# A two-layer graph network on one core: casts and the residual's addition move from the engines to DMA

**Profile.** How to read it: one execution, slowest core, us unless ns; L and a number is a source line. 1 busy time by engine, 2 the same in 40 slices (tenths; PEclk the granted TensorE clock), 3 DMA queues, 4 the chain that set the end, 5 groups by cost and what they waited for, 6 DMA issues and landing times.

```text
span 888.4 us, 26591 instructions
## 1 busy us (share of the span) xinstructions
PE 820.1 (92%) x10273; PEld 656.4 (74%) x10273; DVE 720.9 (81%) x1367; ACT 696.0 (78%) x987; POOL 154.5 (17%) x221
## 2 busy tenths in 40 slices
PE   3998899999999999719999989999899999899996
PEld 3444455555555555309999989999899999899996
DVE  3897687878787877549889898888998889989885
ACT  2676566666666666259999998999999999989993
POOL 0111354546464645100000000000000000000000
PEclk9999999999999999959999999999999999999999
DMA  7346777787878788250041011041101410111011
GB/s 218 101 156 217 277 262 297 286 311 285 315 283 321 277 315 245 51 127 3 24 94 48 0 47 48 10 84 48 47 0 47 95 48 0 47 48 48 0 24 35
DMA packets 74873, 115.30 MB, mean 130 GB/s; under 512 B 55552, under 2 KB 57472, under 8 KB 66656
## 3 DMA queue, kind: packets, MB, share of 16 engines
q1 hardware_dynamic: 63344, 93.14, 31.9%
q0 software_dynamic: 7376, 20.85, 7.4%
q10 hardware_dynamic: 4128, 1.05, 0.6%
HBM read 98.17 MB, written 16.85 MB: 129 GB/s over the span
## 4 chain that ended last, share of the span: by engine, by line
PE 49%; DVE 5%; issue 1%; ACT 1%; DMA 0%; DVEq 0%; ACTq 0%
PE acc L936 49%; DVE sgn L1075 2%; DVE pos L1083 1%; DVE sgn L1065 1%; DVE val L1109 1%; DMA srow<-s_scratch 0%; ACT sgn L986 0%; DVE vtmp L1101 0%; DVE total L1116 0%; DVE yout L1147 0%; DVE ey L1142 0%; DVE total L1121 0%; DVE yout L1134 0%; ACT val L996 0%; ACT ey L1009 0%
## 5 line engine op out<-in xcount | busy, mean ns | idle before, releaser
L986 ACT ACTIVATE sgn<-srow,rbias 128x1024 int8<-128x1024 f32 x384 | 404.7, 1167 | 3.5 <-DMA srow<-s_scratch 2.5
L936 PE MATMUL acc<-val,sgn 128*128 128x130 f16 x4096 | 257.0, 220 | 22.1 <-DVE val L1109 14.7
L936 PEld LDWEIGHTS acc<-val,sgn 128*128 128x128 fp8e4 x4096 | 240.7, 97 | 23.3 <-issue 22.8
L936 PE MATMUL acc<-val,pos 128*128 128x130 f16 x4096 | 253.8, 219 | 2.0 <-DVE pos L1083 2.0
L936 PEld LDWEIGHTS acc<-val,pos 128*128 128x128 fp8e4 x4096 | 238.3, 97 | 2.4 <-issue 2.4
L430 PE MATMUL ps_a<-g,mT 128*128 128x512 f16 x1024 | 236.2, 385 | 2.5 <-DVE mT L696 2.5
L1075 DVE SCALAR_TENSOR_TENSOR sgn<-sgn,mask 128x1024 int32<-128x1024 int32 x128 | 156.4, 1222 | 44.5 <-ACT sgn L986 43.9
L430 PEld LDWEIGHTS ps_a<-g,mT 128*128 128x128 fp8e4 x1024 | 101.4, 99 | 113.5 <-issue 9.1
L533 ACT ACTIVATE junk<-bits 128x2048 uint8<-128x2048 uint8 x64 | 122.2, 1910 | 68.2 <-DVE bits L685 63.4
L1065 DVE TENSOR_SCALAR sgn<-srow,rbias 128x1024 uint8<-128x1024 f32 x128 | 96.0, 750 | 3.0 <-DMA srow<-s_scratch 3.0
L1083 DVE TENSOR_SCALAR pos<-sgn 128x1024 int32<-128x1024 int32 x128 | 87.9, 687 | 9.1 <-PE acc L936 9.1
(11 more groups left out here) (104 smaller groups left out, 613.8 us busy)
## 6 DMA issues: line engine op xcount, KB each, us to landing
stage<-in_adj SPq DMA_DIRECT2D x64, 1024.0 KB, 6.1
srow<-s_scratch SPq DMA_DIRECT2D x16, 512.0 KB, 4.5
mask<-in_x SPq DMA_DIRECT2D x16, 256.0 KB, 2.7
own_scratch<-mask POOLq DMA_DIRECT2D x16, 256.0 KB, 3.0
xt<-in_x POOLq DMA_DIRECT2D x32, 128.0 KB, 3.0
own<-own_scratch POOLq DMA_DIRECT2D x32, 128.0 KB, 5.5
x_scratch<-x POOLq DMA_DIRECT2D x32, 128.0 KB, 2.1
x1s<-x_scratch SPq DMA_DIRECT2D x16, 256.0 KB, 3.4
```

Of the source, the lines that this page charges most:

```text
L936: last = nc.tensor.matmul(acc[j][:, br * VBLK:(br + 1) * VBLK], bytes_of(ring[:, k % size, j * (P // 2):(j + 1) * (P // 2)])[:, b, :], val ...
L986: nc.scalar.activation(sign_bytes(sgn, k, b), srow[:, gr % 2, :], ACT.Sign, bias=rbias[:, 0, gr // NS, 2 * k + b:2 * k + b + 1]).then_inc( ...
```

**Old kernel.**

- median of three runs (lowest, highest): 894.61 us (885.39, 895.58)
- the profiled execution's own time: 890.09 us
- its span in the trace: 888.4 us
- TensorE matmuls busy: 820.1 us, 92%
- VectorE busy: 720.9 us, 81%
- ScalarE busy: 696.0 us, 78%
- GpSimd busy: 154.5 us, 17%
- granted TensorE clock, mean: 0.977

**Reference program.**

```python
h = relu(layernorm(x))
x = x + relu(concat(h @ W_self + b_self, mean_nb(h) @ W_nb + b_nb) @ W_comb + b_comb)   # x1
h = relu(layernorm(x))
Wh = (h @ W).reshape(n, 4, 64)
e = leaky_relu(sl[:, :, None] + sr.T[None, :, :], 0.2)      # sl, sr: Wh with a_l, a_r
alpha = softmax(where(adj + eye > 0, e, -inf), axis=2)      # one for each head
x = x + elu(einsum('nhm,mhd->nhd', alpha, Wh).reshape(n, 256))
```

**Change tried.** The first layer stores x1 - 1 (it is formed there already) in the rows of the output instead of a scratch tensor. The second layer's results are stored by GpSimd with a DMA that adds them to what the output holds, in place of a load of x1, an addition on VectorE and a plain store by SyncE. The values carry + 1 (in the scale of 256), so that the mean that attention takes is one higher, y + 1; the ELU plus 1 is then `min(max(y + 1, 1), exp(y + 1 - 1))`, one operation instead of two. The casts of heads two to four are done by DMAs from GpSimd that convert float32 to float16; ScalarE keeps those of head one. GpSimd issues the casts where their products are made, and one group's store at the end of the next group.

```diff
-    x1_d = nc.dram_tensor("x1_scratch", (NT, P, D), F32, kind="Internal").ap()
+    x1_t = out.rearrange("(k p e) d -> k e p d", p=P, e=2)
...
-                pool.dma_start(x1_d[bass.ds(k * 2 + e, 1)].rearrange("o p d -> p (o d)"), x1[:, e, :]
+                pool.dma_start(x1_t[bass.ds(k, 1), e].rearrange("o p d -> p (o d)"), x1[:, e, :]
                                ).then_inc(x1_out[e], 16)
...
-                nc.scalar.activation(wh[:, e, :], ps_w[:, 0:D], ACT.Copy, scale=VSCALE / WSCALE).then_inc(wh_ready, 1)
+                nc.scalar.activation(wh[:, e, :], ps_w[:, 0:D], ACT.Copy, scale=VSCALE / WSCALE,
+                                     bias=VSCALE).then_inc(wh_ready, 1)
...
-            def load_x1(gr):
-                if gr:
-                    sp.wait_ge(y_ready, gr)
-                sp.dma_start(x1s[:, :, :], x1_v[gr % NS, gr // NS]).then_inc(x1_in, 16)
...
-            def store(gr):
-                sp.wait_ge(y_ready, gr + 1)
-                for e in range(2):
-                    sp.dma_start(out_v[gr % NS, gr // NS, e],
-                                 y[:, :, :].rearrange("p (k e) d -> p e k d", e=2)[:, e]).then_inc(stored, 16)
...
         @block.gpsimd
         def _(pool):
             nc.gpsimd.memset(whx[:, :, DK:DV], VSCALE).then_inc(ones_set, 1)
+            nc.gpsimd.memset(minus_one[:, :], -1.0).then_inc(ones_set, 1)
...
+            def cast(h, c):
+
+                wait_pair(pool, h * NS - 1, CH // 2 * (c + 1) - 1)
+                for br in range(2):
+                    pool.wait_ge(tmp_ready, (h * NCH + c) * 2 + br + 1)
+                    pool.dma_start(val[:, 2 * CH * c:2 * CH * (c + 1), br * VBLK:br * VBLK + DV], vtmp[:, br]
+                                   ).then_inc(hi_in[br], 16)
+
+            def store(gr):
+
+                pool.wait_ge(y_ready, gr + 1)
+                for e in range(2):
+                    pool.dma_start(out_v[gr % NS, gr // NS, e],
+                                   y[:, :, :].rearrange("p (k e) d -> p e k d", e=2)[:, e], accum_op=ALU.add
+                                   ).then_inc(stored, 16)
+
+            for gr in range(1, NG):
+                for q in range(NQ):
+                    if gr % NS in (0, NS - 1):
+                        for h, c in products_at(gr, q):
+                            cast(h, c)
+                    if q == NQ - 1:
+                        store(gr - 1)
+            store(NG - 1)
+            pool.wait_ge(stored, 32 * NG)
...
-                nc.scalar.activation(ey[:, :, :], y[:, :, :], ACT.Exp).then_inc(exp_ready, 1)
+                act.wait_ge(ones_set, 2)
+                nc.scalar.activation(ey[:, :, :], y[:, :, :], ACT.Exp, bias=minus_one[:, 0:1]).then_inc(exp_ready, 1)
...
-                    for h, c in rest_at(gr, q):
-                        highs(h, c)
+                    if gr == 0:
+                        for h, c in rest_at(gr, q):
+                            highs(h, c)
...
             def lows(h, c):
                 for br in range(2):
                     at = br * VBLK
-                    dve.wait_ge(hi_ready, (h * NCH + c) * 2 + br + 1)
+                    if h:
+                        dve.wait_ge(hi_in[br], 16 * ((h - 1) * NCH + c + 1))
+                    else:
+                        dve.wait_ge(hi_ready, c * 2 + br + 1)
...
-            def add_x1(gr):
+            def finish(gr):
 
                 dve.wait_ge(exp_ready, gr + 1)
-                dve.wait_ge(x1_in, (gr + 1) * 16)
-                nc.vector.scalar_tensor_tensor(ey[:, :, :], ey[:, :, :], 1.0, x1s[:, :, :], ALU.min, ALU.add
-                                               ).then_inc(add_step, 1)
-
-            def finish(gr):
-                dve.wait_ge(add_step, gr + 1)
-                nc.vector.scalar_tensor_tensor(y[:, :, :], y[:, :, :], 0.0, ey[:, :, :], ALU.max, ALU.add
+                nc.vector.scalar_tensor_tensor(y[:, :, :], y[:, :, :], 1.0, ey[:, :, :], ALU.max, ALU.min
                                                ).then_inc(y_ready, 1)
...
                     if gr and q == 6:
-                        add_x1(gr - 1)
-                    if gr and q == 7:
                         finish(gr - 1)
```

More of the change, by code:

```diff
@@ L77, in build @@
         layer0(nc, x, adj, W_self, b_self, W_nb, b_nb, W_comb, b_comb, W, a_l, a_r,
-               own_d, x1_d, wh_d, s0_d, mask, mask32, sr, diag, ident)
-        layer1(nc, x1_d, wh_d, s_d, s0_d, mask32, sr, ident, out)
+               own_d, x1_t, wh_d, s0_d, mask, mask32, sr, diag, ident)
+        layer1(nc, wh_d, s_d, s0_d, mask32, sr, ident, out)
 def layer0(nc, x, adj, W_self, b_self, W_nb, b_nb, W_comb, b_comb, W, a_l, a_r,
-           own_d, x1_d, wh_d, s0_d, mask, mask32, sr, diag, ident):
+           own_d, x1_t, wh_d, s0_d, mask, mask32, sr, diag, ident):
     x_v = x.rearrange("(k p e) d -> k p (e d)", p=P, e=2)
@@ L776, in _, with layer1 @@
             low_h1T(NT - 1, 1)
-def layer1(nc, x1_d, wh_d, s_d, s0_d, mask32, sr, ident, out):
-    x1_v = x1_d.rearrange("(s j) p (h d) -> s h p j d", j=NJ, h=H)
+def layer1(nc, wh_d, s_d, s0_d, mask32, sr, ident, out):
     wh_v = wh_d.rearrange("t p (h d) -> h p t d", h=H)
@@ L808, in layer1 @@
         ey = sb("ey", [P, NJ, DK], F32)
-        x1s = sb("x1s", [P, NJ, DK], F32)
+        minus_one = sb("minus_one", [P, 1], F32)
         acc = [ctx.enter_context(nc.psum_tensor(f"acc{j}", [P, 512], F32)) for j in range(NJ)]
@@ L839, in layer1 @@
         wh_in = sem("wh_in")
-        x1_in = sem("x1_in")
+        hi_in = [sem(f"hi_in{i}") for i in range(2)]
         act_signs = sem("act_signs")
@@ L855, in layer1 @@
         exp_ready = sem("exp_ready")
-        add_step = sem("add_step")
         y_ready = sem("y_ready")
@@ L904, in _ @@
             load_s(1)
-            load_x1(0)
             for gr in range(1, NG):
@@ L910, in _ @@
                     next_s(gr)
[L911 to L914, removed]
         @block.gpsimd
@@ L990, in highs @@
             def highs(h, c):
-                if h:
-                    wait_pair(act, h * NS - 1, CH // 2 * (c + 1) - 1)
                 for br in range(2):
@@ L1184, in _ @@
             divide(NG - 1)
-            add_x1(NG - 1)
             finish(NG - 1)
```

**Forecast.** The prediction took TensorE to set the second layer's pace, leaving only its waits to win: 894.6 - 9.5 (waits) - 0.7 (VectorE at the end) + 3 (GpSimd's store) = about 887 us, between 873 and 918.

**Effect.** The edit cost 0.78% of the run time.

The changed kernel takes 900.17 us (median of 20 runs, 895.09 to 903.9) where the kernel before took 893.37 us (20 runs, the three above among them, 885.39 to 896.08): a ratio of 1.0078, 95% interval 1.006 to 1.0097. It is slower, by about 7 us. The profiled execution took 901.78 us, its span is 899.2 us.

The account below looks back on a forecast made before the run.

Parts of the forecast that it names:

- 9.5 us of waits would come back because ScalarE's casts hold up the head changes: Second layer, head changes: without 24 casts on ScalarE and x1's addition on VectorE, all or nearly all 9.5 us return.
- The addition of x1 off VectorE: Second layer: 0.68 us in each of 16 strips leaves VectorE, helping win back the 9.5 us of TensorE's waits.
- The casts would land in the 5.9 us that VectorE leaves them: Between VectorE's second product and a chunk's differences, 5.9 us: both casting DMAs should land, two in 4 to 6 us.
- The end: Kernel's end: 0.7 us of VectorE goes, the store through GpSimd's queue adds an estimated 3 us.
- The way to a slower kernel: Casts: slow GpSimd issue, pairs 3 us late, 12 chunks give 36 us, about 923 us; slower by over 2%: 0.21.

**Why the prediction was wrong.**

**The main cause.** The change took work from ScalarE, which TensorE was not waiting for, and made VectorE's steps later and longer, and VectorE is what TensorE waits for at the three head changes (where the second layer goes on to its next head). TensorE's waits there grew from 9.5 to 11.3 us, behind the longer waits the clock fell at three head changes instead of one (3.2 us), and the last store through GpSimd ended 2.8 us later, net of the addition saved: 8 us in the two traces, 7 us by the medians (900.17 against 893.37 us, ratio 1.0078, interval 1.006 to 1.0097). With the casts back on ScalarE and the rest of the change kept, the waits were 7.8 us and the kernel took 896.37 us, 1.0030 of before (1.0013 to 1.0047): by the ratios the casting DMAs cost 4.3 us of the 7 us, and what is left is about the later end. The forecast was a gain, 887 us from 894.6 us; the sign was wrong. The measured time lies within the stated range of 873 to 918 us, but not by the steps that led to it.

**The step that failed: 9.5 us of waits would come back because ScalarE's casts hold up the head changes.** The trace of before speaks against it. The waits are for VectorE's reading of the sums and for VectorE's masks. These are the two readings of the sums at the first of these head changes in the timeline of before:

```profile
517.80 2.19 ACT L1004 ACTIVATE total<-acc,fac 128x130 f32<-128x130 f32 x8
...
521.34 2.17 DVE L1116 SCALAR_TENSOR_TENSOR total<-acc,fac,total 128x130 f32<-128x130 f32 x8
```

ScalarE's reading began at 517.80 us and VectorE's only at 521.34 us, with no wait for ScalarE: VectorE came late by its own work. The busy shares alone do not tell the two engines apart, as this stretch of before shows (window, us, then busy us and instructions of TensorE's matmuls and weight loads, VectorE, ScalarE and GpSimd, clock, DMA share, GB/s):

```profile
508.00:530.00 22.00, 18.86 (x299) 18.47 (x297) 21.79 (x36) 21.86 (x31) 0.00 (x0) 0.92 0.17 48
```

VectorE was busy for 21.79 of 22 us, and ScalarE for 21.86. Two runs do tell them apart. With ScalarE's casts of heads two to four left out, and nothing in their place, the waits stayed at 7.5 + 2.0 us and the kernel took 1.0016 of before (0.9981 to 1.0051). With VectorE's differences to those casts (they become the low halves) left out instead, the waits halved to 4.5 us, the clock did not fall, and the kernel took 0.9905 (0.9868 to 0.9943). VectorE's load is the cause.

**The addition of x1 off VectorE: right, but small.** With everything of the change but the casting DMAs, the wait for the masks fell from 2.0 to 0.3 us and that for the sums stayed at 7.5 us: 1.7 us. That fits the addition, 0.68 us ahead of each of three masks, but no run takes the addition away alone.

**The casts would land in the 5.9 us that VectorE leaves them: right for the casts alone, wrong beside the rest.** With the casting DMA as the only change VectorE never waited for a cast, and they landed 3.5 to 4.6 us after their issue. In the whole change the second cast of a pair landed 6.0 us after its issue, and the time that VectorE left, from its second product to its first difference, was 5.4 us (510.81 to 516.20 us), as the addition of x1 that had stood in it was gone. The casts were late by another part of the change: SyncE had stored the results and loaded x1 ahead of the next row of scores, and that load of 512 KB went out 7.6 us after VectorE's second product (507.98 to 515.62 us); with both gone it went out 2.6 us after it (510.81 to 513.36 us), among the casts. With that load held back until the casts had landed, they took 4.0 us at most, VectorE's wait for them went from 1.9 us to 0, and TensorE's wait for the masks from 3.0 to 0.9 us. What this was worth in time is not settled: the medians were 900.17 and 898.37 us, the ratios 1.0078 (1.006 to 1.0097) and 1.0036 (1.0007 to 1.0066), and the intervals overlap. The Trainium skill's page "DMA: Bandwidth & Descriptors", section "Issuing engines are not separate DMA queues", says that DMAs of all issuing engines run on the same 16 engines and interleave. The trace agrees, with 6.0 us to landing beside the load and 4.0 us at most with the load held back.

**A cost that the prediction did not have: GpSimd's issue stretches VectorE.** Late in GpSimd's issue of a pair of casts, VectorE's sign operation lasts 0.82 to 0.86 instead of 0.75 us, and at the head changes the mask under the store's issue lasts 0.91 instead of 0.69 us. At the first of the three, 0.07 and 0.22 us make 0.29 us, and TensorE's wait for the sums grew by 0.3 us, from 2.48 to 2.78 us. The store stood behind the third chunk's casts in GpSimd's program, 8 us after its data were ready, and so fell on VectorE's last masks before the sums. With the store ahead of the casts, and the row held back, the wait for the sums fell from 8.3 to 7.8 us, and the mask was back at 0.67 to 0.68 us. The Trainium skill's page "SBUF — State Buffer", section "Who interferes with whom", says that VectorE's `tensor_scalar` can enter a two-port mode, and that an operation in such a mode and GpSimd exclude one another for the whole instruction. The trace agrees in which operations suffer: the two with a single tensor source, both `tensor_scalar`, were stretched, and the one with two beside them stayed at 1.21 to 1.23 us. It does not agree in how much: 0.07 to 0.22 us under issues of 0.9 to 2.5 us, and the masks that began with the issue of a cast kept their 0.69 us. In which mode the operations ran is not shown.

**The end: right in kind, a little short.** Forecast was 3 us more for the store less 0.7 us; measured were 2.8 us net (12.79 against 9.97 us from the last block's start). The forecast went by the time to landing alone. From the last result to the end it was 3.4 us more, and 1.9 us of that were the later and longer issue of the two parts (0.95 us before, 2.88 us on GpSimd). With the plain store and x1's addition kept and only the casts moved, the end was 10.04 us, so the longer end is the accumulating store's.

**The way to a slower kernel was named, with the wrong price and the wrong cause.** It had GpSimd take several microseconds to issue a cast, each pair landing 3 us late. An issue takes 0.9 to 1.15 us. VectorE waited once for each head, not for each chunk, 1.0 us at most. The named mechanism would have given 923 us; the measured time is 900 us.

**What stays open.** How often the clock falls is known from one trace of each kernel. Over these, waits for the sums of 2.48 to 2.59 us were followed by a fall in 5 of 15 cases, waits of 2.77 and 2.78 us in 5 of 6, waits of 1.5 us in none of 3. That longer waits bring it more often is likely from this, not certain, and the 3.2 us of clock in the account are those of two executions. The mean granted clock, which every run has, was 0.971 over the 20 runs of the changed kernel, 0.975 over 25 runs of the kernel before and 0.978 over the four without the differences. It was 0.971 with the casts back on ScalarE too; it takes in the first layer and the idle end, so it does not count the falls at the head changes.

**What to carry to other kernels.**

Before work is moved off an engine, look whether the engine that others wait for is that one. The releaser in the view of waits names it; a busy share near the whole stretch does not, as two engines had it here. A run with the work left out prices the move before it is made. When loads and stores leave a queue, what stood behind them goes out earlier; look what it then runs beside. A DMA that GpSimd issues belongs where VectorE has time to spare, and not at the kernel's end unless what it saves there is more than its own later landing.

**What the runs showed of the hardware that was not expected.**

A casting DMA of 128 x 520 values, 1,024 runs of 130 bytes, lands in a median of 3.7 us and takes GpSimd 0.9 to 1.15 us to issue. A store of 128 KB that adds to the output takes GpSimd 1.3 to 2.5 us to issue and lands in 5.0 us by the median, where SyncE's plain store landed in 2.1 us. Where the granted clock fell to 1.2 GHz behind a wait of 2.5 to 2.8 us, the next two blocks of 32 matmuls took 5.6 to 6.8 us in place of 4.2 us: 1.4 to 2.6 us on top of the wait itself.
